# Another order of steps, and another hand-out of PSUM banks, in a one-core attention and mixture-of-experts kernel

### What does this kernel compute?

```python
x = x + L0_xattn(layernorm(x), ctx)        # softmax(x ctx^T) ctx
x = x + L0_ffn(layernorm(x), ...)          # 16-head attention, q/k/v weights mixed from 2 of 4 experts per sequence
x = x + L1_xattn(layernorm(x), ctx, ...)   # 16-head rotary attention over the context
x = x + L1_ffn(layernorm(x), ...)          # causal 16-head attention + norm, then a mixture of experts:
    # y = x + layernorm(attn) * g1 + b1
    # h  = relu(einsum('nd,edf->enf', y, W1) + b1)     8 experts, all of them computed, 128 -> 512
    # eo = einsum('enf,efd->end', h, W2) + b2          512 -> 128
    # out = y + layernorm(sum of the 2 chosen experts, weighted) * g2 + b2
```

### What was edited?

The two strings get other contents. The steps of a lane keep their order within the lane, every lane has as many steps as before, and the instructions are the same ones; how the lanes are interleaved is other, and which bank each use takes. In the words of the change, the new order was searched with occupancy and latency kept apart and a price for changing the array's division. The diff in full for `ORDER`, and its beginning for `TAKEN`:

```diff
 ORDER = (
-    "0103201401031203210023104420140210343241604612401066600100664216420121060141200243310204210302010032"
-    "2114021102301402120143410221134016203421001213401440102100034423123240136021130220431301012113163043"
-    "2140101323103043143132402000132042410321302302411022355525501035451155421353515452021510325505451530"
-    "5215055410555253552105350152051032514043553010252455350210145505325523535102551245013402155052354315"
-    "0012453204551424051525551105552510543525134512455553105002524525503154253521050523550523125035142551"
-    "2035522552531515250451415235505234251005531551250515452540550120405204515550255102505152524500525405"
-    "5505252512145555012450215555255050521555215102215050515015015215102551255015552555255550512552012552"
-    "5555115555512525215555515551255555125155125555515522155555525555552525552525552555255552555555555255"
+    "0004110001404022141010011234234202466610610123066200130140642362401200134233110024102042103020100232"
+    "1142011023041021201014322011446203141001430131244012032003014422301614230211024320133100133110142310"
+    "2641103424361300313312402030122041030231023402141025253251030551554251354115205520155355015552313051"
+    "5250451302515553255035043132553510251422505314024102301214035524052154055435542505550513550051231540"
+    "2015125302245105511035521055420545204140522255405511531105235451502555321554510253455353510324342551"
+    "2501421554504423255552155505213522535050435251251025155505251505050425052552215512055455002504151025"
+    "2505555552105555255041510551552555010555255155255102205015515251001552050512552525152555550152102555"
+    "5255115555152515211255551552555551525515251555555522155555525555522555525555255255255555555555255552"
...
 TAKEN = (
-    "0123456701234567012345671032457610324567103245362741503627451036712450671240563712405623470156243701"
...
+    "0123456701234567012345607123456071234567012453627405136274051273645123064512307645123507162435017624"
...
```

More of the change, by code:

```diff
@@ L126 @@
 TAKEN = (
-    "0123456701234567012345671032457610324567103245362741503627451036712450671240563712405623470156243701"
[L128 to L136, removed]
+    "0123456701234567012345607123456071234567012453627405136274051273645123064512307645123507162435017624"
+    "3506127435076132560371425630714632057146032571403125740361527401364527135647201354672051436075214736"
+    "0251476102540276514072365014230651423065714203652714376521643571260453716204513627104532716475321634"
+    "7052164370524137052416237045617230526317025634167024536072453604726103547210325476132546153264105264"
+    "7104527630465320745132074156320741563274315647031456732145067231465071236570123651703465217346572134"
+    "6275346720546175240617524361437562146327503642750367425123657412036574120615746124537612645137245137"
+    "2405613720561370521375042375046235701432570214356302514670256174025617435461730461730641257306421572"
+    "3016472305167234051672401563240163214063201437621437562314706234170652346170346152734615732416573246"
+    "0736247013524701325640613425076340257134620457136204713624571306275123076412360751426075312607543216"
+    "2754316207431526047352610743256017432561073426517032"
 )
```

### What does the profiler show before the change?

One profiled execution on the slowest core, in us unless ns is written; L12 is line 12 of the kernel. 1 busy time (PEld: TensorE's weight loads), 2 busy tenths in 40 slices (PEclk: granted clock), 3 DMA queues, 4 the chain that ended last, 5 costly groups with the idle time before them and its releaser, 6 DMA issues.

```text
span 481.6 us, 18875 instructions
## 1 busy us (share of the span) xinstructions
PE 441.8 (92%) x7733; PEld 367.4 (76%) x7733; DVE 346.6 (72%) x1041; ACT 338.6 (70%) x830; POOL 264.0 (55%) x512
## 2 busy tenths in 40 slices
PE   6957888888998999999999999999999999999893
PEld 4834566666666888887888788888798888889793
DVE  3489898888788777598975795778747748446563
ACT  2565778879777776967688768876886586565452
POOL 7892443142158674668545438656554765777302
PEclk9787999999999999999999999999999999999897
DMA  6940000000000000000000000000000000000000
GB/s 184 377 154 1 4 9 9 9 4 3 3 3 14 4 14 1 14 3 3 12 14 4 3 1 4 12 3 3 8 7 3 3 14 1 3 13 1 13 1 12
DMA packets 7948, 11.45 MB, mean 24 GB/s; under 512 B 600, under 2 KB 7224, under 8 KB 7480
## 3 DMA queue, kind: packets, MB, share of 16 engines
q1 hardware_dynamic: 7864, 10.24, 6.3%
HBM read 9.19 MB, written 1.05 MB: 21 GB/s over the span
## 4 chain that ended last, share of the span: by engine, by line
PE 65%; DVE 18%; POOL 10%; issue 4%; ACT 3%; DMA 0%; POOLq 0%; DVEq 0%
PE bk L681 9%; PE bk L670 7%; DVE m L1083 6%; PE bk L743 5%; PE bk L744 5%; PE bk L745 5%; PE bk L690 5%; PE bk L656 4%; PE bk L649 3%; PE bk L694 2%; PE bk L626 2%; ACT w1f L863 2%; PE bk L642 2%; PE bk L590 2%; PE bk L530 2%
## 5 line engine op out<-in xcount | busy, mean ns | idle before, releaser
L884 ACT ACTIVATE hT<-bk,pk 128x256 f32<-128x256 f32 x256 | 107.1, 483 | 35.3 <-PE bk L745 34.6
L1203 POOL TENSOR_TENSOR w2f<-hT,w2f 128x256 f16<-128x256 f32 x112 | 75.0, 673 | 74.0 <-DVE w2f L1098 74.0
L863 ACT ACTIVATE w1f<-bk 128x512 f32<-128x512 f32 (+1 forms) x192 | 98.9, 601 | 22.7 <-PE bk L656 22.1
L1083 DVE TENSOR_REDUCE m<-bk 128x4 f16<-128x512 f32 (+1 forms) x192 | 105.3, 617 | 8.0 <-PE bk L656 7.8
L681 PE MATMUL bk<-w2f,hT 128*128 128x128 f32 x512 | 79.1, 277 | 0.0
L1098 DVE CAST w2f<-hT 128x256 f16<-128x256 f32 x128 | 44.5, 350 | 43.1 <-ACT hT L884 42.8
L743 PE MATMUL bk<-yhi,w1hi 128*128 128x256 f16 x256 | 70.9, 277 | 0.0
L745 PE MATMUL bk<-yhi,w1lo 128*128 128x256 f16 x256 | 70.5, 275 | 0.0
L744 PE MATMUL bk<-ylo,w1hi 128*128 128x256 f16 x256 | 70.5, 275 | 0.0
L681 PEld LDWEIGHTS bk<-w2f,hT 128*128 128x128 f32 x512 | 67.2, 191 | 1.7 <-DVE m L1083 0.2
L670 PE MATMUL bk<-w1f,val 128*32 128x128 f32 (+1 forms) x1536 | 51.4, 275 | 1.2 <-ACT w1f L863 1.1
(11 more groups left out here) (162 smaller groups left out, 971.5 us busy)
## 6 DMA issues: line engine op xcount, KB each, us to landing
w1f<-in_w SPq DMA_DIRECT2D x1, 2048.0 KB, 14.9
w2f<-in_w SPq DMA_DIRECT2D x1, 2048.0 KB, 17.5
pk<-in_pack SPq DMA_DIRECT2D x1, 1690.0 KB, 8.4
xin<-in_x SPq DMA_DIRECT2D x8, 128.0 KB, 2.4
out<-outb SPq DMA_DIRECT2D x8, 128.0 KB, 2.1
ctxT<-in_turned SPq DMA_DIRECT2D x8, 77.0 KB
cin<-in_ctx SPq DMA_DIRECT2D x8, 77.0 KB
hf<-in_half SPq DMA_DIRECT2D x1, 416.0 KB, 10.5
```

The source lines that it names most:

```text
L863: act.activation(probs[0:nk, ring(n, q), :], bank(g, st, q)[0:nk, :], ACT.Exp, scale=SCALE[L]).then_inc(s_exp, 1)
L884: act.activation(hT[:, k % HRING, :], bank(g, st)[:, m * W:(m + 1) * W], ACT.Relu, bias=P("b1")[:, k:k + 1]).then_inc(s_relu, 1)
L1083: dve.tensor_reduce(m8[s][:, i, NT * q:NT * (q + 1), 0], bank(g, st, q)[:, 0:NT * nk].rearrange("p (t k) -> p t k", t=NT), X_AXIS, ALU.max ...
L1203: pool.tensor_tensor(hlo(u), hT[:, k % HRING, :], hhi(u), ALU.subtract).then_inc(s_hlo, 1)
```

### What were the times without the change?

| | before |
|---|---|
| time, median of 3 runs | 483.95 us (482.55 to 484.66) |
| the profiled execution | span 481.6 us, mean granted TensorE clock 0.973 |
| TensorE matmul busy | 441.8 us, 92% of the span |
| TensorE weight load busy | 367.4 us, 76% |
| VectorE busy | 346.6 us, 72% |
| ScalarE busy | 338.6 us, 70% |
| GpSimd busy | 264.0 us, 55% |
| chain of work that ended last | PE 65%, VectorE 18%, GpSimd 10%, issue 4%, ScalarE 3% |

### What was predicted before the run?

The prediction took TensorE to set the time over most of the span, with gaps before 120 us. 483.95 us less 3 us for gaps and 3.3 us for round trips gave 477.7 us, range 468 to 487 us.

### Faster or slower?

New time over old: 0.9902, so faster.

The new order takes 478.09 us (median of 6 runs, 476.76 to 480.46), the old one, run beside it, 483.25 us (482.55 to 484.66). The ratio is 0.9902, with a 95% interval of 0.9875 to 0.9929. Measured once more, with 12 runs, it was 479.10 against 482.59 us, ratio 0.9928 (0.9900 to 0.9956). So the change takes off 3.5 to 5.2 us. The profiled execution took 480.46 us and is the longest of its six; it spans 478.7 us at a mean granted clock of 0.967, where the shortest of the six has 0.986.

What follows compares the result with a forecast made beforehand.

Steps and rivals of the forecast that it cites:

- First term: TensorE gaps from 36 to 48 and 90 to 120 us, 8.15 us; better interleaving was to fill 3 us.
- the remark that the slow clock "may move with it": Slow clock of 24 to 48 us (0.73 to 0.84) may move with the gaps; nothing was put on it.
- Second term: Array's division: putting partitioned steps side by side saves ten round trips at about 0.33 us, 3.3 us in all.
- The sentence that filling gaps wins almost nothing at 240 to 300 us: From 240 to 300 us TensorE is busy 59.19 of 60 us at full clock, so filling gaps wins almost nothing.
- The way to the other side: Grouped steps bring bursts, VectorE and ScalarE fall behind, the 8.15 us of gaps grow by half: 488.0 us; slower, chance 0.20.

### Why the prediction hit the time, and where its steps were wrong

The predicted 477.7 us lies close to the measured 478.1 and 479.1 us, and that is largely luck. The prediction took 3 us off for gaps of TensorE filled before 120 us and 3.3 us for ten round trips of the array's division (used whole, in four parts of 32 rows, or in four of 32 columns). The first brought nothing that can be measured and the second about 1.0 us; most of the 3.5 to 5.2 us that were gained came from elsewhere.

**The cause of the gain.** It lies in the order of the steps behind the first 157 us, mostly in the 219 us after that point, where TensorE is busy for 99% of the time at full clock: there the new order waits 1.1 us less and changes the array's division 14 times less, which is worth about 1.3 us. At 157 us both orders have done the same 274 of their 836 steps, so that they can be exchanged there. With the new order up to there and the old one behind it, the kernel took 482.37 us against 482.77, and on a second chip 482.72 against 482.59: nothing that can be measured. The whole new order beside that took 479.10 us. In the profiles, everything behind that point took 323.8 to 324.3 us in the three with the old order there, and 320.9 to 321.7 us in the three with the new one: 2.7 us on the mean. The measured 3.5 to 5.2 us is more, and no run shows where the rest of it lies. It may lie in the first 157 us: with the new order there they spread over 3.6 us from one execution to another, along with the clock granted. Nor does a run change the hand-out of the PSUM banks alone, so its share in the gain was not told apart from that of the order.

**First term: 3 us of gaps filled before 120 us.** The prediction named the idle time of TensorE at 36 to 48 and at 90 to 120 us, 8.15 us, and expected 3 us of it to go. 3.55 us went: 2.85 in the first and 0.70 in the second. But it bought nothing that can be measured. Over the first 274 steps idle time fell by 3.54 us while busy time rose by 3.97 us, as more of the work ran at the lower clock (1.2 instead of 2.4 GHz). The step that failed is the remark that the slow clock "may move with it", on which nothing was put. In the four profiles with the new order in these steps 13.7, 20.5, 23.9 and 27.3 us ran at the lower clock, and the steps took 155.03, 155.82, 157.77 and 158.65 us, 156.8 us on the mean. In the two with the old order 17.1 us ran at it each time, and they took 157.34 and 156.60 us. Between the first two of the four, 17.1 us would give 155.4 us: at an equal share of the lower clock the closed gaps may be worth 1.2 to 1.9 us, an estimate from these six profiles, and the clock took most of it back. Two of the largest waits in the first 60 us of the old order show which gaps were closed, engine and line that waited, what for, us in all, times, longest:

```profile
PE bk L539 <- POOL xn L1167: 2.9, 3, 1.3
...
PE bk L516 <- DVE m L1083: 2.0, 1, 2.0
```

TensorE stood behind a layer norm on GpSimd and the maxima on VectorE; neither is among the waits of the new order there, whose largest two are

```profile
PE bk L626 <- DVE hl L1066: 2.0, 1, 2.0
PE bk L547 <- ACT qk L794: 1.7, 2, 1.1
```

**Second term: 3.3 us for ten round trips of the array's division.** The mechanism is there and the price was read too high. From one place of the timeline the prediction took 0.22 us one way and 0.11 us back, 0.33 us for a round trip. With one more 32-row matmul ahead of each of 128 pieces of the expert product, which adds 194 changes, the kernel was 17.67 us slower than with the same matmuls on the whole array: 0.091 us a change, 0.18 us a round trip. The number of changes saved was also other than it seems. Fifteen fewer runs of partitioned steps would be 30 changes; but the new order joins 32-row steps to 32-column steps, which is a change too, so that only 11 of 291 are gone (14 fewer between 157 and 376 us, 3 more elsewhere). At 0.091 us that is 1.0 us, not 3.3 us. The Trainium skill, on the page "TensorEngine Tiling (Array Packing)", under Key Properties, says that a change of the tiling mode drains the engine. The trace agrees that it costs time even for a single matmul: 0.21 and 0.16 us from start to start into and out of an extra 32-row matmul, where the same matmul on the whole array has 0.11 and 0.05 us.

**The sentence that filling gaps wins almost nothing at 240 to 300 us.** It holds for the 60 us that it read, which had 0.81 us of gaps, but it led away from the place of the gain. The stretch from 157 to 376 us, cut where both orders have done the same steps, was busy for 216.19 of 218.77 us and still lost 2.54 us. Idle time gave 1.12 us of that (2.58 to 1.46 us), and busy time 1.42 us (216.19 to 214.77 us). Fourteen changes of division fewer (142 to 128), at 0.091 us, would account for 1.3 us of the 1.42, because TensorE counts as busy through them: the record of the pair ahead of an extra 32-row matmul lasts 0.28 us, and that matmul begins 0.21 us after the pair's start. In the end stretch, behind 376 us, idle time fell from 11.03 to 10.45 us. The small waits of TensorE between 157 and 376 us, in the old order and then in the new one:

```profile
PE bk L626 <- DVE hl L1070: 0.5, 1, 0.5
PE bk L608 <- DVE comb L944: 0.5, 1, 0.5
PE bk L642 <- DVE rope L955: 0.4, 1, 0.4
PE bk L590 <- ACT w1f L863: 0.4, 1, 0.4
PE bk L626 <- DVE xn L994: 0.3, 1, 0.3
PE bk L656 <- DVE acc L1014: 0.2, 1, 0.2
```

```profile
PE bk L586 <- DVE m L1083: 0.2, 1, 0.2
PE bk L608 <- DVE comb L944: 0.2, 1, 0.2
PE bk L743 <- DVE acc L1014: 0.2, 1, 0.2
```

**The way to the other side did not come.** The prediction's strongest rival was that grouped steps would bring maxima and exponentials in bursts and lengthen the gaps, up to 488.0 us. Idle time fell instead, by 5.2 us over the whole span.

**What stays open.** With the old order up to 157 us and the new one behind it, the kernel was only 1.3 us faster than the old order (481.50 us against 482.77, interval 0.7 to 2.5 us). With the new order up to 157 us as well, the same rest is worth 3.6 us. In the profiles the first is 2.6 us shorter behind 157 us and the second 2.8 us. By means of all executions instead of medians the two gains are 1.7 and 3.5 us. The mean granted clock of those executions does not explain the difference: it was 0.974 with the new rest alone against 0.972 in the old order, and 0.972 in the whole new order against 0.974 with the new start alone. Whether the new start helps the new rest, or the difference is scatter of the first 157 us, was not settled. Nor was the last 0.1 us of the busy time between 157 and 376 us.

### What carries over to other kernels?

Compare two orders by work done, not by the clock: find points at which both have done the same steps, and measure the stretches between them. Idle time that is closed while the granted clock is at its lower level may come back as longer busy time, while a stretch that reads 99% busy can still shrink, because some of what counts as busy is not work. A cost read from one place of a timeline should be held against the median of all such places before it is multiplied.

### What did the runs show of the hardware?

A change of the array's division costs 0.10 to 0.11 us at the place, into 32 rows and out of them, and 0.091 us in the kernel's time (17.67 us for 194 added changes). A change from 32 rows to 32 columns costs as much as one to the whole array: 0.144 and 0.147 us from start to start. A further whole-array matmul of 128 columns costs 0.04 us in the kernel's time, less than its pace of 0.055 us. The same program's first 274 steps took 155.03 us in one execution and 158.65 us in another, at granted clocks of 0.96 and 0.91, while everything behind them repeated within 0.1 us (323.77 and 323.75 us).
